# Splitting a batch's repeated feature chunk around the fourth key, and scaling its rows later

**Profile.** How to read it: one execution, slowest core, us unless ns; L and a number is a source line. 1 busy time by engine, 2 the same in 40 slices (tenths; PEclk the granted TensorE clock), 3 DMA queues, 4 the chain that set the end, 5 groups by cost and what they waited for, 6 DMA issues and landing times.

```text
span 1165.3 us, 19994 instructions
## 1 busy us (share of the span) xinstructions
PE 1065.2 (91%) x5869; PEld 846.6 (73%) x5870; DVE 662.7 (57%) x1367; ACT 577.0 (50%) x924; POOL 108.3 (9%) x222
## 2 busy tenths in 40 slices
PE   6999989998865189999999999999999999999995
PEld 4665546564421168888899998899999999988994
DVE  6953616660572455575664447776444544677864
ACT  3477998989697234333433333443332332345441
POOL 1000002220233200010010001001000100010101
PEclk9999999999977589999999999999999999999998
DMA  9840001210122532343233224434222522253430
GB/s 303 302 168 0 38 0 73 74 73 0 74 110 88 176 119 84 108 146 121 75 130 131 72 72 161 148 114 150 72 72 74 179 79 81 92 194 108 147 115 23
DMA packets 79513, 126.53 MB, mean 109 GB/s; under 512 B 7765, under 2 KB 40661, under 8 KB 79473
## 3 DMA queue, kind: packets, MB, share of 16 engines
q1 hardware_dynamic: 69025, 100.01, 25.5%
q0 software_dynamic: 8336, 26.01, 6.1%
q10 hardware_dynamic: 2112, 0.01, 0.1%
HBM read 91.62 MB, written 37.90 MB: 111 GB/s over the span
## 4 chain that ended last, share of the span: by engine, by line
PE 58%; DVE 2%; issue 2%; DMA 2%; POOL 0%; ACT 0%; DVEq 0%; POOLq 0%; SPq 0%; ACTq 0%
PE PS L1424 30%; PE PS L1473 27%; DMA xin<-dispatched 2%; PE PS L1412 1%; DVE y_out L1130 1%; DVE hh L1087 0%; DVE xl L1107 0%; POOL out_dram L493 0%; DVE y_out L1117 0%; ACT relu_out L682 0%; DMA dispatched<-x_all,slot_idx 0%; DVE w2l L1078 0%; PE PS L1439 0%; DVE hx L1101 0%; ACT xh L687 0%
## 5 line engine op out<-in xcount | busy, mean ns | idle before, releaser
L682 ACT ACTIVATE relu_out<-PS,b1T 128x512 f32<-128x512 f32 (+1 forms) x256 | 137.7, 581 | 439.0 <-PE PS L1424 371.8
L585 ACT ACTIVATE h_ring<-featT,txtT 128x512 f32<-128x512 f32 (+1 forms) x400 | 247.2, 708 | 23.1 <-PE PS L1322 22.5
L1424 PE MATMUL PS<-xh,w1h 128*128 (+2 forms) x704 | 234.8, 334 | 7.6 <-DVE xl L1107 5.5
L1424 PE MATMUL PS<-xl,w1h 128*128 (+2 forms) x704 | 234.0, 332 | 0.0
L1424 PE MATMUL PS<-xh,w1l 128*128 (+2 forms) x704 | 233.9, 332 | 0.0
L1087 DVE CAST hh<-relu_out 128x512 fp32r<-128x512 f32 x192 | 82.0, 427 | 257.3 <-ACT relu_out L682 257.3
L1473 PE MATMUL PS<-w2h,hh 128*128 128x512 f32 x506 | 202.4, 400 | 0.0
L1473 PE MATMUL PS<-w2l,hh 128*128 128x512 f32 x506 | 197.9, 391 | 0.0
L1473 PE MATMUL PS<-w2h,hl 128*128 128x512 f32 x506 | 197.5, 390 | 0.0
L1424 PEld LDWEIGHTS PS<-xh,w1h 128*128 128x128 f32 x704 | 133.4, 189 | 17.3 <-issue 10.1
L1424 PEld LDWEIGHTS PS<-xl,w1h 128*128 128x128 f32 x704 | 133.5, 190 | 6.7
(11 more groups left out here) (193 smaller groups left out, 1089.4 us busy)
## 6 DMA issues: line engine op xcount, KB each, us to landing
w1s<-in_L_ffn_w_dram SPq DMA_DIRECT2D x64, 512.0 KB, 4.3
w2s<-in_L_ffn_w_dram SPq DMA_DIRECT2D x64, 512.0 KB, 3.6
dispatched<-blank POOLq DMA_DIRECT2D x1, 10320.0 KB, 32.8
xin<-dispatched SPq DMA_DIRECT2D x7, 1290.0 KB, 7.5
x_all<-in_x_dram SPq DMA_DIRECT2D x8, 1024.0 KB, 13.6
out_dram<-x_all SPq DMA_DIRECT2D x8, 1024.0 KB, 4.8
b2wide<-in_L_ffn_b_dram SPq DMA_DIRECT2D x8, 256.0 KB, 8.4
xin<-dispatched SPq DMA_DIRECT2D x5, 258.0 KB, 4.1
```

Source lines behind the costliest of these rows:

```text
L585: ins = act.activation(h_ring[:, slot, c, :].rearrange("p k s -> p (k s)"), featT[bb % 2][:, c, :], ACT.Tanh, bias=txtT[:, c, bb, col])
L682: ins = act.activation(relu_out[:, f, cols], src, ACT.Relu, bias=b1T[:, ds(j * QF + f, 1)])
L1424: ins = pe.matmul(dst, wt[k][:, c, f * P:(f + 1) * P], xt[:, ds(e % 2, 1), c, a:z].rearrange("p k n -> p (k n)"), start=(c == 0 and m == 0 ...
```

**Starting point.**

| what | value |
| --- | --- |
| time, median of 3 | 1166.47 us (1166.32 to 1166.71) |
| profiled execution, its time | 1167.12 us |
| profiled execution, its span | 1165.3 us |
| busy PE / DVE / ACT | 1065.2 / 662.7 / 577.0 us |
| passes (`rho_rows` copies) | 25 |
| granted PE clock, 180 to 300 us | 1.00 |
| granted PE clock, 300 to 320 and 320 to 340 us | 0.91, 0.59 |

**Task.**

```python
# attention, with features = layernorm(x)
txt_proj = einsum('btd,de->bte', textual_features, Ws)
feat_proj = einsum('bfd,de->bfe', features, W)
h = tanh(txt_proj[:, None, :, :] + feat_proj[:, :, None, :] + b)
rho = einsum('bftd,d->bft', h, w[:, 0]) + (1.0 - q_masks)[:, None, :] * NEG
att = softmax(rho, axis=-1)
txt_h = einsum('bft,btd->bfd', att, textual_features)
x = x + tanh(txt_h . Wcw + bcw) * features + tanh(txt_h . Wcb + bcb)
# experts, with h2 = layernorm(x), top 1 of 8, capacity 640 rows each
x = x + top_prob * (relu(h2 @ w1[idx] + b1[idx]) @ w2[idx] + b2[idx])
```

**Change tried.** In a batch's second and later passes, seven of chunk 0's twelve products are issued after the third key's products and ahead of the wait for the fourth key, and five after the fourth key; in its first pass all twelve stay behind the fourth key. The last two batches' passes have no chunk and are as before. The scaling of a batch's rows becomes a function of its own, called behind the next transposes' split and the raw logits' copy instead of at the end of `second_rows`; for the last three batches it is called right after `second_rows`, as before.

```diff
+    CUT = 7
...
+            def scale_rows(bb):
+
+                scale, offset = affine[:, 0, :], affine[:, 1, :]
                 for i in range(NI):
                     ins = dve.tensor_scalar(x_all[:, bb, i, 0:D], x_all[:, bb, i, 0:D],
                                             scale[:, i:i + 1], offset[:, i:i + 1], ALU.mult, ALU.add)
...
                 if bb + 3 < B:
                     x_parts(bb + 3)
                 read_raw(bb + 2)
+                if 1 <= bb:
+                    scale_rows(bb - 1)
...
             second_rows(ep, B - 3)
+            scale_rows(B - 3)
             rows_of_group(k0)
             second_rows(ep, B - 2)
+            scale_rows(B - 2)
...
             second_rows(ep, B - 1)
+            scale_rows(B - 1)
...
+            def chunk_products(c2, some):
+
+                products = [(wt, xt, c) for wt, xt in ((W_high, xnT_high), (W_low, xnT_high), (W_high, xnT_low))
+                            for c in range(DC)]
+                for k in some:
+                    wt, xt, c = products[k]
+                    ins = pe.matmul(bankA[c2], wt[:, c, c2 * P:(c2 + 1) * P], xt[:, c, :],
+                                    start=(k == 0), stop=(k == 3 * DC - 1))
+                return ins
+
             def project_chunk(c2):
...
+                return chunk_products(c2, range(3 * DC))
...
-            def key_products(kk, first):
+            def key_products(kk, first, spare=False):
                 wait_apart(pe, s_rfree, kk + 1)
                 for t in range(G):
+                    if spare and t == G - 1:
+                        chunk_products(0, range(CUT))
                     slot = t if first or t >= EXTRA else t + G
                     wait_apart(pe, s_h, kk * G + t + 1)
...
+                if spare:
+                    chunk_products(0, range(CUT, 3 * DC))
...
                     with pe.If(g < 1):
                         key_products(k0 + g, True)
+                        if bb + 2 < B:
+                            pe.wait_ge(s_tfree, (bb + 3) * DC)
+                            project_chunk(0)
                     with pe.Else():
-                        key_products(k0 + g, False)
-                    if bb + 2 < B:
-                        pe.wait_ge(s_tfree, (bb + 3) * DC)
-                        project_chunk(0)
+                        key_products(k0 + g, False, bb + 2 < B)
                     tokens_first(k0 + g, g)
```

More of the change, by code:

```diff
@@ L1218, in raw_logits @@
                 ins.then_inc(s_lraw, 1)
-            def project_chunk(c2):
[L1222 to L1226, removed]
+            def chunk_products(c2, some):
[6 more added lines that the diff above has]
+                return ins
+            def project_chunk(c2):
+                return chunk_products(c2, range(3 * DC))
             def project(n):
```

**After the run.** Run time stayed within half a per cent, up by 0.38%.

The kernel became slower: 1170.84 us (median of 11 executions, 1168.58 to 1173.71) against 1166.14 us before (median of 11, 1163.17 to 1167.52). The ratio is 1.0038, with a 95% interval of 1.0026 to 1.005. The profiled execution of after took 1169.04 us, with a span of 1167.3 us; that of before 1167.12 and 1165.3 us. So the two traces show 2.0 us of the 4.7 us by which the medians differ, and 0.5 us of those stand ahead of the second batch's keys (ACT starts them at 77.42 us instead of 76.93 us), where the change does nothing yet.

The account below looks back on a forecast made before the run. Up to 312 us ACT's tanh was taken to bound the passes, PE and DVE every batch's end. Gains of 1.4 + 6.4 + 1.9 - 1.5 = 8.2 us, kept as 7.5 us, gave 1159.0 us, range 1155.0 to 1164.0.

Parts of the forecast that it names:

- The work behind the fourth key is about 1.4 us earlier: Last pass of a batch: seven products, 1.67 us, go into PE's 1.41 us idle time, so later work comes about 1.4 us earlier.
- The fourth key is late by about 0.25 us: Last pass of a batch: the seven products overfill PE's idle time, delaying the fourth key by about 0.25 us.
- Less the one behind a two-pass batch, about 1.5 us: Two-pass batch's end: PE lags ACT without idle time to fill; seven products ahead of the fourth key take back about 1.5 us.
- the four at 1.6 us: Four of the six batch ends with the chunk, between first and last: a gain of 1.6 us each, 6.4 us together.
- 1.4 us for the first batch end: First of the six batch ends that have the chunk: a gain of 1.4 us.
- With the scaling out of the way the copies begin about 1.7 us earlier: DVE at batch ends: feature copies, behind 1.91 us of scaling, begin about 1.7 us earlier, with raw logits and next first keys.
- 1.9 us for the last batch end: Last of the six batch ends that have the chunk: a gain of 1.9 us.
- The way to a slower end: Late scaling holds score copies, stalls return, only the fourth key's delay remains: about 2.9 us, 1169.4 us; chance of slower 0.05.

**Why the prediction was wrong.**

**Main cause.** The kernel is slower because seven of the twelve products now stand ahead of a batch's last key. DVE's attention step, and ACT's gate tanh ahead of the next batch's keys, hang on that key, so the gate comes as much later as the key does. Counted from where ACT was done with the batch's tanh tiles, the key was 0.33 us later at the end of the five-pass batch and the gate wait 0.33 us longer (3.97 to 4.30 us); 1.30 and 1.30 us in the three-pass batch (1.14 to 2.44 us); about 2.4 and 2.35 us in the two-pass batch (3.13 to 5.48 us). ACT's waits for the gates rose in all from 11.5 to 15.3 us, while its waits for ring slots, which the change was to shorten, fell only from 16.1 to 13.2 us. With the split alone, and the scaling in its old place, the kernel took 1170.67 us, as long as the change (1170.84 us); with the scaling moved alone 1165.91 us, as before (1166.14 us, and 1166.60 us on that chip). With three products ahead instead of seven it took 1164.70 us. With seven extra products ahead of the key and all twelve behind it, it took 1174.75 us and the gate waits were 20.0 us.

**"The work behind the fourth key is about 1.4 us earlier": this step failed.** It took the time of the seven products off all that stands behind the key. The tokens' products did come 1.26 us earlier, counted from ACT's last tanh, but the next chunk only 0.12 us. Behind the fourth key DVE must copy the scores out, and PE goes through the tokens' products, the loop's end and the loads of the next batch's counts; the sum had no term for that way. From the end of the copy to PE's next instruction took 2.33 us at a batch's end (210.62 to 212.95 us) and 1.86 us between two passes (202.37 to 204.23 us). From the fourth key to the next chunk it was 5.09 us with twelve products behind the key, 4.63 us with nine and 4.64 us with five. So not 1.67 us but 0.45 us could be gained there, and the key's own 0.33 us went off that. PE's idle time of 1.0 us at batch ends is the rest of this way and, but for what the clock did behind it (below), no loss of its own.

**"The fourth key is late by about 0.25 us": the mechanism was right, the term too small, and its weight was missed.** Where PE keeps up with ACT it was 0.33 us later (0.57 us after ACT's end instead of 0.24 us). ACT was done at 295.08 us, and the key began at 295.65 us, behind the last of the seven products. The Trainium skill, page "PSUM — Partial Sum Buffer", section "Engine vs sequencer instructions", says that matmuls start and complete in program order; the trace agrees. The prediction took this delay only off the gain of the work behind the key; but the gate waits start from this key, and there it is a loss.

**"Less the one behind a two-pass batch, about 1.5 us": the lag was seen, but the sum let it only cancel a gain, and it has more victims.** This batch's end stood among the four at 1.6 us, and 1.5 us was taken off, so a gain of 0.1 us was left. Measured from that batch's first keys to the next batch's, it took 30.01 us (213.58 to 243.59 us) instead of 28.44 us, 1.57 us longer. And PE lags in the three-pass batch's last pass too, for which the full gain of 1.6 us was forecast. One lagging pass took 8.26 us (195.97 to 204.23 us) instead of 7.29 us; with three products ahead and nine behind, and no idle time, it took 7.64 us. So about 0.35 us of the 0.97 us go with changing between key and chunk products twice instead of once, and 0.62 us with seven and five instead of three and nine, 0.55 us of idle time at the pass's end among them. PE caught up more slowly, and that batch's gate wait rose from 1.14 to 2.44 us.

**"1.4 us for the first batch end": wrong from the start.** The first batch has one pass, and the split acts only from the second pass on. The wait behind it was 5.71 us before and 5.76 us after. The profile's 25 passes over eight batches did not show which batch has how many; the tanh counts of ACT's timeline did.

**"With the scaling out of the way the copies begin about 1.7 us earlier": the mechanism was right, the size too large.** Behind the five-pass batch DVE's late start was 0.73 us and became 0.17 us, and PE's idle time before the raw logits fell from 2.00 to 1.46 us. There was no more to be had, because PE's own work behind the key was no earlier. In the batches before, the gain goes back at once: the first pass's score copy now waits for the scaling, and the second pass starts with 0.5 us of idle time. With the scaling moved alone, the five-pass batch's first ring wait fell from 1.60 to 1.27 us and its second rose from 0.96 to 1.37 us.

**"1.9 us for the last batch end": the ring wait there fell by 0.24 us.** It was 6.45 us before and 6.21 us after; with the scaling moved alone it was 5.02 us, 1.4 us less. In the change the clock stands between: at 300 us, behind two idle stretches of PE of 1.40 and 1.00 us, the granted clock was 0.66 of full speed for 5 us, and chunk 1's twelve products took 4.44 us (300.29 to 304.73 us) instead of 2.81 us. The trace of before had such a stretch near 170 us (0.68 from 170 to 175 us) and one from 312 us on, so low clocks are no loss of the change alone.

**The way to a slower end: its time was near, its mechanism half right.** It had the stalls come back because the late scaling holds the score copies, and only the fourth key's delay remain: about 2.9 us, 1169.4 us. Slower had one chance in twenty; the measured time was 1170.84 us. The late scaling is not what made the kernel slower, since without it the time was the same (1170.67 us). It does add to the two-pass batch's gate wait, which was 5.04 us with the split alone and 5.48 us in the change. The delay of the key is the cause, but it was put at 0.25 us in five last passes, of which the first batch's has no split, and at 1.67 us in one lagging batch; it was 1.30 us in a second lagging batch and about 2.4 us in the first. That the sum came near the measured time is in part luck.

**What stays open.** The traces of before and after differ by 2.0 us, the medians by 4.7 us; the longer executions (up to 1173.71 us) have no trace. That the rest is due to the split too is shown by timing alone. With five products behind the key and none ahead, the gates came back (the two-pass batch's wait was 3.54 us) with the idle time still there, but the clock fell at several batch ends and the time was 1169.23 us, against 1167.42 us for the kernel before on that chip; so no run shows what the time would be with the key on time and the short run of products behind it at full clock.

**What to carry to other kernels.**

Idle time in front of a wait is free only up to its length, and only in the passes that have it: fill it to less than the shortest such gap (here 1.41 us, which three products fit and seven do not), and look up which passes lag, since there is no gap to fill there. Before work is taken from behind an instruction, ask what else must run there and how long that takes: here another engine's copy and PE's own way through the loop took 4.6 us, and only 0.45 us of the products' time stood out beyond it. And when one wait is shortened, read the other waits of the same engine in the same stretch; their sum, not the one wait, is what moves the end.

**What the runs showed of the hardware.**

Where no products were queued, PE's way from the end of DVE's copy to its next work was 1.86 us between passes, 0.96 us of it the tokens' products and about 0.5 us idle at the loop's end, and 2.33 us at a batch's end, with 1.0 us idle. One more condition in the loop, in the kernel with the split from the third pass on, raised that idle time from 0.51 to 0.79 us, by 0.28 us. The Trainium skill, page "Advanced Engine Details and Errata", section "Control Flow Timing", gives about 0.11 us for a compare and branch. The whole condition cost more than twice that here; no run shows a single branch by itself.

The granted clock went with the number of repeated products of chunk 0 in a later pass, in one trace each. With only five, PE's granted clock was 0.83 to 0.96 of full speed in five windows between 100 and 320 us, and four products took 1.91 us at its lower level, 1.2 GHz, instead of 1.07 us at 2.4 GHz; with twelve, in the kernel before, it was 0.91 in two such windows; with nineteen it was 1.00 in every window from 60 to 320 us. At the end of the five-pass batch the clock fell in all four kernels in which PE stood idle there for 1.0 us, with 1.13 to 1.41 us of idle time ahead of a key of the same pass: from 300 to 305 us it was 0.66 in the change, with the split alone and with only five products in a later pass, and 0.79 with the split from the third pass on. In the four kernels without the 1.0 us of idle time it was 1.00 there. At other batch ends with 1.0 us of idle time, as in the change at 212 and 242 us, it stayed at 1.00.
